# Where a fused transformer kernel queues the loads that its first attention step does not need

### Which function is being tuned?

```python
x = L0_attn_x
x = x + _L0_attn_ref(_layernorm(x, axis=-1), L0_attn_q_kernel, L0_attn_k_kernel, L0_attn_v_kernel, L0_attn_out_kernel)
x = x + _L0_ffn_ref(_layernorm(x, axis=-1), L0_ffn_weight, L0_ffn_bias)
x = x + _L1_attn_ref(_layernorm(x, axis=-1), ...)
...
# _L0_attn_ref: 16 query heads in 4 groups, 4 key/value heads, head size 128, window of 128
q = rope(x @ q_kernel); k = rope(x @ k_kernel); v = x @ v_kernel
logits = tanh(q * HD**-0.5 @ k.T / 50) * 50          # masked to pos-128 <= s <= pos
return softmax(logits) @ v @ out_kernel               # out_kernel: 2048 x 256
# _L0_ffn_ref: alpha = mean(|w|) by row; x @ (where(w >= 0, 1, -1) * alpha).T + bias
```

### Which lines change?

The out weights of l0_attn leave the list at the program's begin. A new SyncE program in the stage issues them in two halves, after 4 and after 6 value products of step 0. The other loads, which are generators now, follow one by one behind the value products of units 0, 2, 4 and 6 of step 1, and then of step 2: first l0_ffn's weight and bias together, then the five tiles of l1_attn. TensorE waits for both halves where it waited for the one transfer.

```diff
-                                  (W.q[:, :, FIRST:], q[:, :, FIRST:], W.q_rest_in),
-                                  (W.o[:], G.dram["L0_attn_out_kernel"].rearrange("(h p) n -> p h n", p=P), W.o_in)):
+                                  (W.q[:, :, FIRST:], q[:, :, FIRST:], W.q_rest_in)):
                 sp.dma_start(dst, src).then_inc(sem, 16)
-            other_loads(sp)
...
         with Stage(nc, G) as block:
+            @block.sync
+            def _(sp):
+
+                def after(t, units):
+
+                    sp.wait_ge(pv_done, now(t, UNITS, units, credit=True))
+
+                o = G.dram["L0_attn_out_kernel"].rearrange("(h p) n -> p h n", p=P)
+                for half in range(2):
+                    after(0, 4 + 2 * half)
+                    heads = slice(half * NH // 2, (half + 1) * NH // 2)
+                    sp.dma_start(W.o[:, heads], o[:, heads]).then_inc(W.o_in, 16)
+                for n, _ in enumerate(other_loads(sp)):
+                    after(1 + n // 4, 1 + 2 * (n % 4))
...
                     if t == 0:
-                        pe.wait_ge(W.o_in, 16)
+                        pe.wait_ge(W.o_in, 2 * 16)
...
     def load(sp):
         sp.dma_start(W.w[:], G.dram["L0_ffn_weight"].rearrange("(k p) n -> p k n", p=P)).then_inc(W.w_in, 16)
         sp.dma_start(W.bias[:], G.dram["L0_ffn_bias"].partition_broadcast(P)).then_inc(W.w_in, 16)
+        yield
...
                 def load_ahead(sp):
-                    load_f0(sp)
-                    load_l1(sp)
+                    yield
+                    yield from load_f0(sp)
+                    yield from load_l1(sp)
```

More of the change, by code:

```diff
@@ L263, in _, with l0_attn_tiles @@
                                   (W.v[:], by_rows("L0_attn_v_kernel"), W.v_in),
-                                  (W.q[:, :, FIRST:], q[:, :, FIRST:], W.q_rest_in),
-                                  (W.o[:], G.dram["L0_attn_out_kernel"].rearrange("(h p) n -> p h n", p=P), W.o_in)):
+                                  (W.q[:, :, FIRST:], q[:, :, FIRST:], W.q_rest_in)):
                 sp.dma_start(dst, src).then_inc(sem, 16)
-            other_loads(sp)
-        l0_attn_tiles(nc, G, W, norm, nx, between)
-def l0_attn_tiles(nc, G, W, norm, nx, between):
+        l0_attn_tiles(nc, G, W, norm, nx, other_loads, between)
+def l0_attn_tiles(nc, G, W, norm, nx, other_loads, between):
     with Phase(nc, "l0a") as ph:
```

### Where does the old version spend its time?

One profiled execution on the slowest core, in us unless ns is written; L12 is line 12 of the kernel. 1 busy time (PEld: TensorE's weight loads), 2 busy tenths in 40 slices (PEclk: granted clock), 3 DMA queues, 4 the chain that ended last, 5 costly groups with the idle time before them and its releaser, 6 DMA issues.

```text
span 960.1 us, 12190 instructions; the slowest of 8 cores (954.9 to 960.1 us)
## 1 busy us (share of the span) xinstructions
PE 891.5 (93%) x4164; PEld 568.0 (59%) x4164; DVE 589.4 (61%) x1355; ACT 361.8 (38%) x753; POOL 265.2 (28%) x354
## 2 busy tenths in 40 slices
PE   4899999999999899988989999996999998999996
PEld 3677777786786454454555555454445376665655
DVE  5753763653616576695877898971443347736685
ACT  0543443434421554483534454440432314331151
POOL 1120321312214264642334343332121320102141
PEclk9999999999999998999999999998999999999998
DMA  8900000000002100033455755553810000000000
GB/s 243 291 1 1 1 2 0 1 1 1 1 12 67 56 0 1 0 77 77 114 151 129 181 133 125 138 121 78 248 39 1 0 1 1 1 0 1 1 1 11
DMA packets 32733, 55.40 MB, mean 58 GB/s; under 512 B 8088, under 2 KB 20640, under 8 KB 32544
## 3 DMA queue, kind: packets, MB, share of 16 engines
q1 hardware_dynamic: 32672, 54.63, 22.1%
HBM read 26.04 MB, written 0.26 MB: 27 GB/s over the span
## 4 chain that ended last, share of the span: by engine, by line
PE 61%; DVE 21%; issue 7%; ACT 3%; DMA 2%; POOL 2%; SPq 2%; PEld 1%; PEldq 1%; DVEq 0%; POOLq 0%; ACTq 0%
PE l1a_score L1468 7%; PE l0a_proj L424 5%; PE l0a_y L533 4%; PE l0a_pv L494 4%; PE l1a_pv L1485 4%; DVE l1a_score L1551 4%; PE f2b_hid L2600 3%; PE f1b_hid L1782 3%; PE l1a_pv L1499 3%; PE l0a_score L476 3%; DVE l1a_probs L1558 2%; PE f2b_out L2630 2%; PE f1b_hid L1793 2%; DVE l0a_rope_b L655 2%; DVE l0a_rope_b L656 2%
## 5 line engine op out<-in xcount | busy, mean ns | idle before, releaser
L1551 DVE CUSTOM_DVE_ANT_0 l1a_score<-l1a_score,l1w_future 128x128 f32<-128x128 f32 (+7 forms) x128 | 95.6, 752 | 41.7 <-PE l1a_score L1468 40.6
L387 POOL TENSOR_SCALAR_AFFINE_SELECT l0a_probs<-l0a_probs 64x256 f32<-64x256 f32 x112 | 48.5, 433 | 175.3 <-ACT l0a_probs L600 160.1
L1468 PE MATMUL l1a_score<-l1w_kA,l1q_q 128*128 128x512 f32 (+3 forms) x192 | 75.2, 501 | 4.0 <-DVEq L98 2.4
L1468 PE MATMUL l1a_score<-l1w_kB,l1q_q 128*128 128x512 f32 (+3 forms) x192 | 74.8, 499 | 2.4 <-ACT l1a_probs L1526 2.3
L202 POOL TENSOR_TENSOR g_rstd<-g_veps,g_minus_half 128x2 f32<-128x2 f32 x29 | 20.4, 704 | 204.6 <-DVE g_veps L196 204.1
L1526 ACT ACTIVATE g_slot<-l1a_score,l1a_neg_max 128x128 f32<-128x128 f32 (+6 forms) x64 | 46.5, 728 | 66.6 <-DVE l1a_neg_max L1551 57.2
L1526 ACT ACTIVATE l1a_probs<-l1a_score,l1a_neg_max 128x256 f32<-128x256 f32 (+6 forms) x64 | 48.2, 754 | 47.0 <-DVE l1a_neg_max L1551 40.8
L494 PEld LDWEIGHTS l0a_pv<-l0a_v,l0a_probs 128*128 128x128 f32 x480 | 57.0, 192 | 13.6 <-issue 12.1
L494 PE MATMUL l0a_pv<-l0a_v,l0a_probs 128*128 128x129 f32 x480 | 60.6, 279 | 4.5 <-DVE l0a_enc L687 4.5
L424 PE MATMUL l0a_proj<-g_xnT,l0w_q 128*128 128x256 f32 x256 | 59.3, 384 | 2.2 <-DVE l0a_rope_b L656 2.2
L1430 POOL COPY l1w_q<-g_slot 32x768 f32<-32x768 f32 (+4 forms) x44 | 37.9, 861 | 81.7 <-DVE g_slot L1558 68.3
(11 more groups left out here) (397 smaller groups left out, 1801.0 us busy)
## 6 DMA issues: line engine op xcount, KB each, us to landing
l1w_rot<-l1a_probs SPq DMA_DIRECT2D x48, 128.0 KB, 2.3
l1w_q<-g_slot SPq DMA_DIRECT2D x36, 128.0 KB, 2.4
l1w_q<-g_slot SPq DMA_DIRECT2D x36, 96.0 KB, 2.2
l1w_rot<-l1a_probs SPq DMA_DIRECT2D x36, 96.0 KB, 2.2
l1w_q<-g_slot SPq DMA_DIRECT2D x24, 112.0 KB, 2.3
l1w_rot<-l1a_probs SPq DMA_DIRECT2D x24, 112.0 KB, 2.3
f2w_w<-in_f_w SPq DMA_DIRECT2D x2, 1280.0 KB
l0w_o<-in_L_attn_out_kernel SPq DMA_DIRECT2D x1, 2048.0 KB, 22.5
```

The lines of the kernel that those rows point to most:

```text
L387: nc.gpsimd.affine_select(out=part[at, :, at], in_=part[at, :, at], compare_op=ALU.is_ge, fill=0.0, base=0, pattern=[[0, GROUP], [sign, P ...
L1468: ins = nc.tensor.matmul(out[:, lo:hi], Q.q[:, h // 2, h % 2, i * P:(i + 1) * P], keys[:, b, lo:hi], start=True, stop=True)
L1551: nc.vector.tensor_tensor_reduce(scores_of(n), scores_of(n), W.future[:, SEQ - (n // NH + 1) * P:SEQ], -1.0, FAR, ALU.add, ALU.min, neg_ma ...
```

### How long did it take before?

| | |
|---|---|
| time, median of 3 runs (lowest, highest) | 981.34 us (978.84 to 984.89) |
| profiled execution: its own time, its span on the slowest core | 961.82 us, 960.1 us |
| spans of the 8 cores | 954.9 to 960.1 us |
| busy share of the span: TensorE, VectorE, ScalarE, GpSimd | 93%, 61%, 38%, 28% |
| chain that ended last, by engine: TensorE, VectorE, DMA | 61%, 21%, 2% |
| out weights of l0_attn: size, issue at, time from issue to landing | 2,048 KB, 9.23 us, 22.5 us |
| l0_ffn weight: size, issue at, time from issue to landing | 256 KB, 10.24 us, 21.4 us |
| small transfers within l1_attn: size, median from issue to landing | 128 KB, 2.3 us |

### What did the forecast say?

At the program's begin DMA was taken to bound the kernel, with VectorE waiting for the sine table. The terms 2.2 + 1.4 - 1.5 gave 2 us more, 983 us, range 978 to 987.

### Faster or slower?

Run time went up by 0.7%.

The change made the kernel slower by a little: the ratio to the kernel before is 1.007, with a 95% interval of 1.0048 to 1.0092, or 6.7 us of 962 us. On this chip some executions run with one die at a lower clock; the three times of before in the table at the top (978.84 to 984.89 us), a fourth of 983.93 us and one of the changed kernel (1,086.51 us) were of that kind, so the ratio stands on the others: 961.96 and 963.76 us before, 966.77 to 972.06 us after. (The plain means of these times differ by 5.9 us.)

What follows compares the result with a forecast made beforehand.

Steps and rivals of the forecast that it cites:

- TensorE's wait: Before step 1's keys: the second half of the out weights lands near 68.3 us, asked for at 65.88 us; about 2.2 us lost.
- VectorE's wait: In step 1: l0_ffn weight and bias land near 104.5 us, read at 101.73 us; 1.4 us charged for later rotations.
- The sooner sine table: At the program's begin: without the out weights in its way the table lands 1.5 us sooner, the whole first step with it.
- The loads of l1_attn: Among the other loads, now issued behind value products of steps 1 and 2: needed far later, cost nothing.

### Why was the prediction nearly right, and which of its terms failed?

The prediction was that the kernel would stay within 1%, 2 us slower: 2.2 us for a new wait of TensorE, 1.4 us for a new wait of VectorE, less 1.5 us saved at the program's begin. The kernel became 0.7% slower (ratio 1.007, 1.0048 to 1.0092), 6.7 us. The direction and the two waits were right; the size was three times the forecast, since the saving did not come and both waits cost more than their terms. (The 983 us started from a median of before of 981 us, which the comparable runs of before, 962 to 964 us, do not share; what was forecast of the change is a ratio of 1.002.)

**Main cause.** Two loads are issued so late that their readers wait for them, in a stage where TensorE has no idle time to give. The second half of the out weights is issued after the sixth value product of step 0, a half takes 5.3 to 6.8 us (each core's median), and TensorE stood still for 1.95 to 3.42 us on every core. The l0_ffn weight and bias are issued after the first value product of step 1, and VectorE waited 3.0 to 4.1 us for them. With the out weights alone issued earlier (after one and three value products), the first wait was gone on all cores and l0_attn ended 3.1 us sooner on the mean; with the l0_ffn weight and bias alone issued earlier (after the first value product of step 0), the second was gone and the stretch behind the first out product was back from 210.9 to 209.1 us; with both, l0_attn's last out product started at 282.6 us on the mean, against 282.3 us before the change and 287.3 us after it. On the mean of the cores 2.55 us of TensorE's wait, 0.8 us of slower clock behind it and 1.8 us from VectorE's wait, less 0.25 us from a sooner start, make 4.9 of these 5.0 us.

**TensorE's wait (2.2 us in the sum): right in mechanism, short in size.** It was 2.55 us on the mean of the cores. The forecast's own figures came nearer than the 2.2 us that it wrote down: the issue at 62.63 us plus 3.6 us for the bytes plus 2.3 us is 68.5 us, 2.65 us behind the 65.88 us at which TensorE asks. What the sum lacked is what the wait does to TensorE's clock. On three of the eight cores the granted clock fell to the lower of its two levels, 0.50 or 1.2 GHz (cores 0, 4 and 7), and the products behind the wait (the next step's keys) took 5.2 to 6.5 us instead of 3.6 us. With 16 products of no use put into the idle time the keys took 3.7 us on all eight. The Trainium skill, page "TensorE: Matmul & The Clock Gate", section "HAM oscillation — how this bites in real kernels", tells of a kernel whose every wait for a load throttles TensorE, so that its next products start cold; this trace shows the same on those three cores, behind one wait. The time is that of the slowest core, and these three are the last to reach l0_attn's last out product (289.5 to 290.0 us, the other five by 287.2 us). On core 4, 3.1 us of wait, 1.8 us of clock and 1.2 us from VectorE's wait make 6.1 us, and it came there 6.2 us later (289.5 against 283.3 us).

**VectorE's wait (1.4 us): right, a little short.** It cost 1.8 us on the mean (210.94 less 209.15 us, from the first to the last out product), and for the most part by the way that was forecast: the rotations that follow run late and hold up the second value product behind the wait by 1.77 us instead of 0.56 us, on every core. The first value product behind it, which was to start on time, had to wait too, 0.2 to 0.9 us on six of the eight cores.

**The sooner sine table (1.5 us): this step failed.** The argument was that more bytes had been moved when the sine table landed than were due, and that a third to a half of this surplus was the out weights. The first rotation, which needs the table, started at 16.07 us on the mean of the cores before the change and at 15.82 us after it, 0.25 us sooner. That the whole first step would move with the table was right: on each core of before the keys of step 1 start 47.4 to 47.7 us behind this rotation. With the out weights put back into the list at the begin, and nothing else, it was 16.40 us, against 15.8 to 16.3 us in all kernels that queue them later: a difference of 0.1 to 0.6 us, which the spread of 2 to 4 us between the cores of each kernel covers, and nothing near 1.5 us. The forecast rested on one core, the slowest, whose rotation came at 18.43 us; the eight cores of the same execution ranged from 14.59 to 18.43 us, and this core lay at the far end. The value and query weights (2 MB) are queued between the sine table and the out weights and would be enough for the surplus of 1 MB; that they are what shares the engines with the table was not tried. The Trainium skill, page "DMA: Bandwidth & Descriptors", section "Queues, rings and completion order", has each DMA engine consume the descriptors of a ring in order; the rotation's times agree, in that a transfer put behind the table made no difference to it beyond that spread (16.40 against 15.8 to 16.3 us).

**The loads of l1_attn: cost nothing in l0_attn, as forecast.** With the two late loads moved forward and these left between the value products, the stretch from the first to the last out product was 209.16 us, and 209.15 us before the change. From there to the last out product of l2_ffn that kernel took 1.0 us more than before (630.7 against 629.7 us), but the other kernels with the same loads took 629.1 to 630.2 us.

**What stays open.** Why the clock fell on some cores and not on others after waits of the same length; what else shares the DMA engines with the sine table; and whether the kernel with both loads early is equal to the one before to better than some tenths of a per cent (964.4, 964.6 and 961.5 us, where before ranged from 960.4 to 965.8 us).

### What carries over to other kernels?

A load moved from the program's begin to a later point gains only what it had held up, and here that was nothing that could be seen: look first whether something was late because of it, on all cores. Where it goes instead, put it a whole transfer plus a margin ahead of its reader (a core's median for 1 MB, with all eight cores loading, was 5.3 to 6.8 us in the changed kernel and up to 8.5 us where the l0_ffn loads were issued in the same stretch), and count a wait of TensorE with the slower clock that may follow it, on the slowest core. The Trainium skill, page "DMA: Bandwidth & Descriptors", section "Rules for kernel authors", says to issue a DMA early and to wait on its semaphore late; the run with the out weights issued after one and three value products instead of four and six bears it out, with no wait of TensorE left.

### What was not expected of the hardware?

- TensorE's granted clock fell after single idle times of 1.87 to 3.6 us between long busy stretches. In the changed kernel five cores kept their clock after 1.95 to 2.31 us and three lost it after 3.13 to 3.42 us; with the l0_ffn weight issued earlier seven lost it, one after 1.87 us, and the one that kept it had waited 2.09 us. The length of the wait alone does not decide.
- The loads at the program's begin, the same list up to the sine table in every kernel, land at very different times on the eight cores: the first rotation, which needs the sine table, started between 14.1 and 18.9 us in the traces of this study, a spread of 4.8 us.
- Loads of 1,024 KB, issued on all cores at about the same time, in the changed kernel took a median of 5.3 to 5.6 us on five cores and 6.3 to 6.8 us on three, and these three are the cores with the longest waits.
